# Gate and up product in three rounded single passes, and value products normalised in place, in a two-layer attention and feed-forward kernel

**Profile.** The page is one execution under the profiler, slowest core; times in us unless marked ns, Lnnn a source line. Parts: engine busy times, 40 slices in busy tenths (PEclk is TensorE's granted clock), DMA queues, the critical chain, the costliest instruction groups (busy, mean ns, idle before and its releaser), DMA issues. The chain is left out here.

```text
span 2374.3 us, 42501 instructions
## 1 busy us (share of the span) xinstructions
PE 2169.1 (91%) x13914; PEld 1433.7 (60%) x13914; DVE 1745.6 (74%) x4355; ACT 1495.1 (63%) x2635; POOL 1594.5 (67%) x1756
## 2 busy tenths in 40 slices
PE   3999999999999999999999659999999999996994
PEld 2666666666666666666666336666666666664883
DVE  6766666667666766676676458888888888884995
ACT  4545454455445544544454638888898888896883
POOL 5666666666666666666676726888888788883563
PEclk9999999999999999999999969999999999998997
DMA  5000000000000000000000010000000000000554
GB/s 180 23 2 2 3 4 2 2 4 2 3 2 3 2 3 2 4 2 3 2 2 1 28 30 10 17 11 20 16 11 16 17 12 16 7 7 28 163 163 141
DMA packets 59060, 57.50 MB, mean 24 GB/s; under 512 B 9953, under 2 KB 44193, under 8 KB 58721
## 3 DMA queue, kind: packets, MB, share of 16 engines
q1 hardware_dynamic: 52800, 42.54, 6.0%
q0 software_dynamic: 4992, 10.30, 1.3%
q10 hardware_dynamic: 1056, 2.10, 0.3%
HBM read 36.31 MB, written 18.60 MB: 23 GB/s over the span
## 5 line engine op out<-in xcount | busy, mean ns | idle before, releaser
L728 ACT ACTIVATE probT<-score_t 128x512 f32<-128x512 f32 (+3 forms) x768 | 335.0, 488 | 561.4 <-PE score_t L578 557.2
L993 POOL TENSOR_TENSOR prob_sum<-prob_sum,probT 128x1024 f32<-128x1024 f32 (+3 forms) x256 | 415.9, 1624 | 51.3 <-ACT probT L728 28.0
L824 DVE TENSOR_REDUCE neg_part<-work 128x2 f32<-128x1024 f32 (+3 forms) x256 | 250.1, 1020 | 96.2 <-PE work L558 96.2
L590 PE MATMUL av<-probT,v_sb 128*64 128x512 f32 (+3 forms) x1536 | 288.4, 496 | 0.0
L1616 PE MATMUL l_bank<-l_h,l_w 128*128 128x512 f32 x512 | 230.5, 593 | 1.0 <-ACT l_x L1720 1.0
L1748 DVE TENSOR_SCALAR l_xhat<-l_bank,l_mv,l_rstd 128x128 f32<-128x128 f32 x512 | 173.2, 401 | 46.6 <-POOL l_rstd L1508 42.3
L1665 ACT ACTIVATE l_h<-l_bank,l_col 128x512 f32<-128x512 f32 x256 | 175.2, 686 | 23.5 <-PE l_bank L1583 22.4
L590 PEld LDWEIGHTS av<-probT,v_sb 128*64 128x64 f32 x1536 | 96.0, 136 | 140.9 <-issue 111.3
L1000 POOL TENSOR_TENSOR prob_sum<-probT 128x768 f32<-128x768 f32 x64 | 136.0, 2125 | 54.0 <-ACT probT L728 54.0
L985 POOL TENSOR_SCALAR_AFFINE_SELECT probT<-probT 128x256 f32<-128x256 f32 x256 | 120.0, 469 | 71.9 <-ACT probT L728 71.9
L824 DVE TENSOR_REDUCE neg_max<-work 128x2 f32<-128x256 f32 (+3 forms) x128 | 103.3, 826 | 85.2 <-PE work L558 85.2
(11 more groups left out here) (301 smaller groups left out, 6058.7 us busy)
## 6 DMA issues: line engine op xcount, KB each, us to landing
e_w_raw<-in_e_w SPq DMA_DIRECT2D x46, 256.0 KB
sorted_rows<-sink SPq DMA_DIRECT2D x1, 6072.0 KB, 19.3
e_rows<-sorted_rows SPq DMA_DIRECT2D x23, 264.0 KB, 3.3
l_w<-in_l_w SPq DMA_DIRECT2D x16, 256.0 KB, 2.7
resid<-in_x SPq DMA_DIRECT2D x4, 512.0 KB, 7.6
ffn_x_raw<-in_x SPq DMA_DIRECT2D x32, 64.0 KB, 1.8
out<-resid SPq DMA_DIRECT2D x8, 256.0 KB, 2.5
w_raw<-in_wqkv SPq DMA_DIRECT2D x1, 1536.0 KB, 8.4
```

Source lines behind the costliest of these rows:

```text
L590: ins = pe.matmul(av[half(h), c0:CH], v_sb[:, t // 2 % 2, j, t % 2 * P + h * DH:t % 2 * P + h * DH + DH], probT[:, n % RING, h, c0:CH], st ...
L728: act.activation(probT[:, n % RING, h, c0:CH], st[:, (2 * n + h) % 3, c0:CH], ACT.Exp, scale=SCALE)\
L824: slots.release(dve.tensor_reduce(to.rearrange("p h a -> p (h a)"), work[:, slots.at("rows", n, r), :, 0:width], AX.X, ALU.max, negate=Tru ...
L993: pool.tensor_tensor(to, to, slot, ALU.add).then_inc(summed.sem, 1)
```

**Starting point.**

| what | value |
| --- | --- |
| time, median of 3 runs (lowest to highest) | 2376.46 us (2374.78 to 2380.42) |
| the profiled execution's own time, and its span | 2376.14 us, 2374.3 us |
| busy in the span: TensorE (PE), VectorE (DVE), ScalarE (ACT), GpSimd (POOL) | 91%, 74%, 63%, 67% |
| from 200 to 600 us (attention): PE, DVE, ACT, POOL busy | 387.99, 272.86, 201.41, 261.93 us |
| granted TensorE clock from 200 to 600 us | 1.00 |

**Task.**

```python
# x: 4 x 1024 x 128, xn = layernorm(x)
scores = einsum('bhqd,bhkd->bhqk', Q, K) / sqrt(64) + causal_mask
z = exp(scores - max(scores)); S = z / (sum(z) + ghost)
attn = einsum('bhqk,bhkd->bhqd', S, V) @ Wo.T + Wo_b

def fp4_linear(x, w):                      # blocks of 16 on the last axis
    return einsum('bsk,nk->bsn', fp4_quant_dequant(x), fp4_quant_dequant(w))
gate = fp4_linear(xn, w_gate)              # 128 -> 352
y = fp4_linear(xn, w_up)                   # 128 -> 352
ffn = fp4_linear(silu(gate) * y, w_down)   # 352 -> 128
x = x + attn + ffn
```

**Change tried.**

- The turned gate and up weights are kept as a rounded high half (ScalarE) and the rest as a low half (VectorE), in the first stage. ScalarE does its part earlier in its program.
- The turned x tile of the feed-forward is split in the same way in every turn. ScalarE makes the high half; a new VectorE subtraction makes the low half and now releases the PSUM slot.
- The product is three single passes each for gate and up (high by high, high by low, low by high) in place of one f32 product each.
- The value products are copied out of PSUM straight into `av_sb` and multiplied there in place; `av_raw` is gone. The copy waits for an output product of the pair before, in place of the multiplication of the turn before.

```diff
@@ first_norm, scalar @@
+            def keep_gate_up():
+                for j in range(2):
+                    act.wait_ge(wturned.sem, 3 * j + 3)
+                    act.activation(raw.wgu_hi[:, j * INNER:(j + 1) * INNER], bank[GATE + j][:, 0:INNER], ACT.Copy)\
+                       .then_inc(wkept.sem, 1)
...
             for c in range(CHUNKS):
                 normalise(c)
                 if c:
                     keep_hi(c - 1)
+                if c == 1:
+                    keep_gate_up()
...
-            for j in range(2):
-                act.wait_ge(wturned.sem, 3 * j + 3)
-                act.activation(raw.wguT[:, j * INNER:(j + 1) * INNER], bank[GATE + j][:, 0:INNER], ACT.Copy)\
-                   .then_inc(wkept.sem, 1)
@@ first_norm, vector @@
             low_half(1)
+            for j in range(2):
+                dve.wait_ge(wkept.sem, j + 1)
+                dve.tensor_tensor(raw.wgu_lo[:, j * INNER:(j + 1) * INNER], bank[GATE + j][:, 0:INNER],
+                                  raw.wgu_hi[:, j * INNER:(j + 1) * INNER].bitcast(F32), ALU.subtract)
             quantize_weights(wd_rows[:], wdq_rows[:], INNER // QB)
@@ attention, tensor, ffn_up @@
                 for i in range(2):
-                    ins = pe.matmul(work[:, slots.at("ffn_up", m), i, 0:INNER], fxT[:],
-                                    raw.wguT[:, i * INNER:(i + 1) * INNER], start=True, stop=True)
+                    to, w = work[:, slots.at("ffn_up", m), i, 0:INNER], slice(i * INNER, (i + 1) * INNER)
+                    pe.matmul(to, fx_hi[:], raw.wgu_hi[:, w], start=True, stop=False)
+                    pe.matmul(to, fx_hi[:], raw.wgu_lo[:, w], start=False, stop=False)
+                    ins = pe.matmul(to, fx_lo[:], raw.wgu_hi[:, w], start=False, stop=True)
                 ins.then_inc(gated.sem, 1)
@@ attention, scalar @@
             def copy_av(t, g):
                 act.wait_ge(valued.sem, valued.at(t, TC if g == 0 else UNITS))
-                if t:
-                    act.wait_ge(av_done.sem, av_done.at(t - 1, g + 1))
-                act.activation(av_raw[:, g, :], av[:], ACT.Copy).then_inc(av_out.sem, 1)
+                hold(act, outed, outed.at(t // 2 - 1, g + 1))
+                act.activation(av_sb[:, t % 2, g, :], av[:], ACT.Copy).then_inc(av_out.sem, 1)
...
             def ffn_keep_x(m):
                 act.wait_ge(x_turned.sem, m + 1)
                 hold(act, gated, m)
-                slots.release(act.activation(fxT[:], work[:, slots.at("ffn_x", m), 0, 0:P], ACT.Copy), "ffn_x", m)
+                act.activation(fx_hi[:], work[:, slots.at("ffn_x", m), 0, 0:P], ACT.Copy).then_inc(x_high.sem, 1)
@@ attention, vector @@
-                dve.tensor_tensor(av_sb[:, t % 2, g, :], av_raw[:, g, :], rden[:], ALU.mult)\
-                   .then_inc(av_done.sem, 1)
+                own = av_sb[:, t % 2, g, :]
+                dve.tensor_tensor(own, own, rden[:], ALU.mult).then_inc(av_done.sem, 1)
...
+            def ffn_low_x(m):
+                dve.wait_ge(x_high.sem, m + 1)
+                slots.release(dve.tensor_tensor(fx_lo[:], work[:, slots.at("ffn_x", m), 0, 0:P],
+                                                fx_hi[:].bitcast(F32), ALU.subtract), "ffn_x", m)
...
                     if step == 5 and second(t):
                         add_out(t, 0)
+                    if step == 2 and then:
+                        ffn_low_x(n)
                     if step == 2 and now:
                         ffn_binades_h(t)
```

More of the change, by code:

```diff
@@ L428, in attention @@
         rden = sbuf(ctx, nc, "rden", [P, CH])
-        av_raw = sbuf(ctx, nc, "av_raw", [P, 2, CH])
         av_sb = sbuf(ctx, nc, "av_sb", [P, 2, 2, CH])
@@ L438, in attention @@
         fx_max, fx_scale, fx_rinv = (sbuf(ctx, nc, f"ffn_x_{n}", [P, D // QB]) for n in ("max", "scale", "inverse"))
-        fxT = sbuf(ctx, nc, "ffn_x_turned", [P, D])
+        fx_hi = sbuf(ctx, nc, "ffn_x_high", [P, D], F32R)
+        fx_lo = sbuf(ctx, nc, "ffn_x_low", [P, D], F32R)
         sig = sbuf(ctx, nc, "ffn_sigmoid", [P, INNER])
@@ L468, in attention @@
         x_normed, x_scaled, x_binade = count("ffn_x_normed", 1), count("ffn_x_scaled", 4), count("ffn_x_binade", 2)
-        x_pool, x_turned = count("ffn_x_rounded", 4), count("ffn_x_turned", 1)
+        x_pool, x_turned, x_high = count("ffn_x_rounded", 4), count("ffn_x_turned", 1), count("ffn_x_high", 1)
         gated, clamped, sig_made = count("ffn_gate_up_ready", 1), count("ffn_gate_clamped", 1), count("ffn_sigmoid", 3)
@@ L2231, in first_buffers @@
     raw.shift = sbuf(ctx, nc, "n1_shift", [P, TILES])
-    raw.wguT = sbuf(ctx, nc, "wguT", [P, 2 * INNER])
+    raw.wgu_hi = sbuf(ctx, nc, "wgu_high", [P, 2 * INNER], F32R)
+    raw.wgu_lo = sbuf(ctx, nc, "wgu_low", [P, 2 * INNER], F32R)
     raw.wdT = sbuf(ctx, nc, "wdT", [P, 3, D])
```

**After the run.** Change in run time: +3.1%.

| what | before | after |
| --- | --- | --- |
| time, median | 2375.86 us (4 runs) | 2450.48 us (4 runs, 2446.82 to 2454.29) |
| ratio, 95% interval | | 1.0309 [1.0292, 1.0326] |
| span of the profiled execution | 2374.3 us | 2444.9 us |
| start of the last output product of the attention stage | 1336.96 us | 1404.68 us |
| TensorE waits for a VectorE maximum ahead of the denominators | 12.6 us in 15 waits, longest 0.8 | 52.5 us in 16, longest 3.3 |

The change costs about 75 us by the medians. The profiled execution after is the fastest of its four, so the spans differ by 70.6 us only; 67.7 of them are there at the end of the attention stage.

A forecast was written before the change was run, and what follows sets the result against it. It took TensorE to bound the attention stage (about 40 us a turn, 32 turns). 2376 - 8 (passes) + 38 (late maximum), less a few microseconds given back by later waits, made about 2402 us, range 2369 to 2416.

The forecast's parts named there:

- which side: Whole kernel: slower than before, chance 0.65; same 0.2, faster 0.15.
- the mechanism of the wait: Attention stage, VectorE: the subtraction makes POOL's additions catch both exponent operations; maximum and denominators move back about 2.4 us, 16 turns.
- the sum left the clock out: Whole kernel: 2376 - 8 + 38, less a few microseconds given back by later waits, about 2402 us.
- the late maximum: Attention stage, ahead of the denominators: about 2.4 us later in 16 turns, 38 us lost.
- the passes: Gate and up product: six rounded passes replace four f32 records, 1.45 to about 1.2 us a turn, 8 us gained.
- the rest costs nothing: In-place product and weight halves: same operand sizes and engine order, new wait long over, halves in ScalarE's idle time.
- the weight halves: First stage: splitting the weights falls into ScalarE's idle time there.
- what later waits would give back: Attention stage: later waits for the same maxima give back a few microseconds of the loss.

**Why the prediction failed in size.**

**The main cause.** The kernel is about 75 us slower (2450.48 against 2375.86 us) because one VectorE subtraction of 0.29 us a turn was put ahead of two exponent operations whose operands all lie in SBUF (on-chip memory outside PSUM). With that subtraction left out, the kernel takes 2377.56 us against 2379.17 before; with it added alone to the kernel before, 2461.61 us. In every second turn of the attention stage it moves the first of the two operations past the start of a 2.4 us GpSimd addition. Each of the two then lasts until the addition that runs beside it has ended, 2.27 and 2.45 us in place of 0.34. The maximum behind them frees TensorE's PSUM slot late, TensorE waits 3.3 us, and its clock falls to half for 3.4 or 6.8 us.

**Right: which side, and the mechanism of the wait.** The prediction said that both operations would be caught where one was caught before, and that the wait ahead of the denominators would grow from 0.84 us by about 2.4 us in 16 turns, 38 us. It grew to 3.29 us; the sum over the stage went from 12.6 us in 15 waits to 52.5 us in 16, 39.9 us more. The sixteenth, in the first turn, was not there before. Cutting GpSimd's addition to 0.22 us brought the two operations to 0.33 and 0.34 us and the kernel to 2364.19 us. Moving the two behind the maxima left them held up, 2.02 and 2.47 us, and the kernel at 2362.3 us, against 2379.17 before. The Trainium skill, page "SBUF — State Buffer", section "SBUF: two separate sides", says that VectorE and GpSimd have one pair of SBUF ports in common. A VectorE operation in a 2-port mode, or one with two SBUF inputs, contends with GpSimd for it, and whichever starts first holds it for its whole instruction. The traces agree: the held operation ended 0.2 us after GpSimd's, one that began 0.13 us ahead of GpSimd's addition kept its 0.34 us, and a VectorE operation that reads PSUM and one SBUF tile kept its length beside a GpSimd addition (0.68 us for the spread of the maxima).

**Wrong: the sum left the clock out.** It priced the late maximum as waiting time alone. Each wait of 3.2 or 3.3 us came with a stretch in which TensorE ran at half its clock, begun between 0.5 us ahead of the wait's end and 1.5 us behind it. In one such turn the denominators took 1.97 us in place of 1.08, eight value products 3.10 in place of 1.94, and the granted clock from 381 to 388 us was 0.53, the lower level (1.2 GHz) for nearly all of it, after TensorE had idled 3.29 us. The trace's clock record has 16 such stretches of 3.4 or 6.8 us, and a seventeenth of 3.4 us in the stage's last turn, together 71.7 us, where before it had none. At half clock they cost at most half of that, 36 us, an estimate. The sum then is 39.9 + 36 - 7 (the passes, below) = 69 us, and the stage ended 67.7 us later. The Trainium skill, page "TensorE: Matmul & The Clock Gate", section "HAM oscillation — how this bites in real kernels", warns that idle gaps between bursts of matmuls put the array back to the slow clock, each time anew. The traces agree: 0.84 us of idling, and 1.45 us in the kernel with two value products ahead of the denominators, left the clock at 1.00, and 3.29 us did not. Over the traces of the six kernels that have this wait, none of its 46 occurrences of at most 1.5 us came with a stretch at half clock, and each of the 33 of 3.2 or 3.3 us did. The kernel with two value products ahead of the denominators, with VectorE as late as ever, took 2380.79 us. The prediction had the 3.2 us wait in its own numbers (0.84 + 2.4) and did not ask what it does to the clock; with the term, the forecast would have been near 2440 us.

**Right in size: the passes.** A gain of 0.25 us a turn was forecast, 8 us. The product went from 1.38 to 1.15 us from start to start, 0.23 us a turn or 7 us in 32. The near hit is in part luck: the forecast set the length of the old product's record, 1.45 us, against about 1.2 us for the new one, and both were a little too long. With the subtraction left out, the stage after attention began 5.8 us earlier than before. In the total, that kernel differs from the one before by less than the measurement can tell (ratio 0.9991 [0.998, 1.0001]).

**Right or nearly so: the rest costs nothing.** The in-place multiplication kept its length (median 1.14 us in both kernels), and its new wait appears nowhere. Almost right for the weight halves, which were to fall into idle time: the attention stage starts 0.6 us later (44.76 against 44.15 us).

**Wrong: what later waits would give back.** The forecast took a few microseconds off, as later waits for the same maxima would be shorter. The later waits for maxima in a turn are unchanged over the stage, 8.4 against 8.3 us and 6.2 against 6.2.

**Open.** Stretches at half clock are now 3.4 and now 6.8 us long behind the same wait; what decides it was not tried. The seventeenth stands behind idle times of at most 0.8 us each, in a last turn where TensorE was busy for 17.55 of 21.1 us; the kernel before had the same idle times there and kept its clock, and the cause is not shown. The spans differ by 70.6 us, within 2 us of the sum above, and no run resolves that rest; the medians differ by 74.6. One case lies between the short waits and the long ones. Ahead of the stage's last output product, where TensorE had been less busy, it idled 2.27 us in all seven kernels. The clock fell during that product in five of them (it took 2.62 to 3.65 us), and not in the kernel before (2.02 us) nor in the one with GpSimd's addition cut short.

**What to carry to other kernels.**

Before an instruction is added to VectorE, look at what stands behind it that works in SBUF alone, and at when GpSimd's next long instruction begins: crossing that start made an operation of 0.34 us last 2.27 us, and the one behind it then ran into the next addition. Put such operations behind the ones that free TensorE's buffers, not ahead: here that order alone turned a kernel of 2450 us into one of 2362. When a change lengthens a wait of a busy TensorE to some 3 us, price the clock too, which here cost nearly as much as the wait, and look for matmuls that can be moved into the gap.

**What the runs showed of the hardware.**

- Two VectorE operations in a row can each be held up by a GpSimd addition of its own: 0.34 us each alone, 2.27 and 2.45 us with GpSimd additions back to back. GpSimd's next addition began at 377.56 us, 0.14 us after the last one had ended, and VectorE's second operation at 377.65.
- The clock's penalty went with the length of one idle stretch: 52.5 us of waiting in stretches of 3.2 to 3.3 us came with 68.3 us at half clock (and 3.4 us more in the last turn); 23.0 us in stretches of at most 1.5 us came with none in the stage. A single wait of 3.2 us, in the kernel with GpSimd's addition cut short, came with one stretch of 3.4 us.
- An average of the granted clock over a long stretch can hide this: the stage's clock read 0.97 over 1,344 us, while one window of 7 us behind a wait read 0.53.
